# Order of weight stores and weight pieces in the first slot loop, and the layout of the second routing's lane one-hots

### Which function is being tuned?

```python
x = x + 0.5 * ffn(layernorm(x), gate_w, gate_b, bias, w1, b1, w2, b2)
x = x + attention(layernorm(x), Wq, Wk, Wv, Wa, Wb, Wg, Wo, conv_q, conv_k, conv_v, rms_w)
x = x + 0.5 * ffn(layernorm(x), gate_w, gate_b, bias, w1, b1, w2, b2)

# ffn: 8 experts, top 2, hidden width 352
scores = xf @ gate_w.T + gate_b + bias
top_scores, top_idx = top_k(scores, 2)
gates = softmax(top_scores)
comb = sum(one_hot(top_idx, 8) * gates[..., None], axis=1)
h = silu(einsum('td,ehd->teh', xf, w1) + b1)
y = einsum('teh,edh->ted', h, w2) + b2
out = einsum('ted,te->td', y, comb)
```

### What was edited?

- All eight stores move into the first eight turns, and in each turn the piece is issued ahead of the store. The four stores of the first tiles are gone.
- In the first routing the two low pieces between the halves of the slot matmuls move behind them.
- The high part of expert 4 is made in two halves on ScalarE, the second behind the first tile's high part; VectorE's waits follow.
- In the second routing the lane one-hots are laid out with the token tile innermost, compared with a table of the same layout that GpSimd fills. TensorE then reads a one-hot with a step of 16 elements (32 bytes).

```diff
--- before.py
+++ after.py
@@ -66,7 +66,6 @@
 CUTS = [(at, min(CH, FW - at)) for at in range(0, FW, CH)]
 HALVES = ((0, 3 * CH), (3 * CH, FW))
 LATER = OWN + BYPE
-SOON = 4
 LOW_BANKS = (6, 7, 0, 1)
 FIRST_BANKS = {2: 5, 3: 3}
 BY_PE = (2, 5, 8, 11, 14)
@@ -202,7 +201,7 @@
         late = Layout(late_at)
         OHlo, OHhi = [], []
         for at in (lay2, late):
-            OHlo.append(at([2, NT, P], F16))
+            OHlo.append(at([2, NT, P] if at is lay2 else [2, P, NT], F16))
             OHhi.append(at([2, NT, HI_PAD], F16))
         OHtok = [lay2([2, NT, HI_PAD], F16)]
         assert lay2.at <= 0
@@ -248,6 +247,7 @@
         y_last = Layout(-ATT)([2, NT, D])
         rows_last = [lg[1][:, g] for g in range(NCH - 1)] + [x2_tail]
         OHtok.append(lay([2, NT, HI_PAD], F16))
+        lanes = Layout(35400)([P, NT], F16)
         OHgate.append(lay([2, 2 * NT, HI_PAD], F16))
         assert lay.at <= E * FW
 
@@ -323,6 +323,7 @@
         s_count = sem("s_count")
         s_rank = sem("s_rank")
         s_tiles = sem("s_tiles")
+        s_lanes = sem("s_lanes")
         h_xt, h_xh, h_xl = (sem(n) for n in ("h_xt", "h_xh", "h_xl"))
         s_ohs = sem("s_ohs")
         s_inv = sem("s_inv")
@@ -395,26 +396,19 @@
 
             def slot_weights():
 
-                def save(j):
-                    sp.dma_start(w_saved[bass.ds(j, 1), :, :].rearrange("a p w -> p (a w)"),
-                                 wexp[:, bass.ds(j, 1), :].rearrange("p a w -> p (a w)")).then_inc(w_save, 16)
-
                 def turn(j, keep=False):
                     sp.wait_ge(a_lo, j + 1)
+                    sp.dma_start(apiece, att_w[bass.ds(j, 1), :, :].rearrange("a p w -> p (a w)")).then_inc(a_in, 16)
                     if keep:
-                        save(j + SOON)
-                    sp.dma_start(apiece, att_w[bass.ds(j, 1), :, :].rearrange("a p w -> p (a w)")).then_inc(a_in, 16)
-
-                sp.wait_ge(w_ready, OWN)
-                sp.wait_ge(w_low, len(CUTS) * BYPE)
-                for j in range(SOON):
-                    sp.wait_ge(m_xt, 6 + j)
-                    save(j)
+                        sp.dma_start(w_saved[bass.ds(j, 1), :, :].rearrange("a p w -> p (a w)"),
+                                     wexp[:, bass.ds(j, 1), :].rearrange("p a w -> p (a w)")).then_inc(w_save, 16)
+
                 sp.wait_ge(s_slotg, 1)
                 sp.wait_ge(w_ready, E - BYPE)
-                with sp.Fori(0, E - SOON) as j:
+                sp.wait_ge(w_low, len(CUTS) * BYPE)
+                with sp.Fori(0, E) as j:
                     turn(j, True)
-                with sp.Fori(E - SOON, PIECES) as j:
+                with sp.Fori(E, PIECES) as j:
                     turn(j)
 
             def tiles_landed(k, n):
@@ -656,6 +650,7 @@
                     add_out(c - 1, 3)
             for g in range(NCH):
                 std_of(2 * NCH + 1 + g, g)
+            count(lanes, 0, [[1, P], [0, NT]], 0).then_inc(s_lanes, 1)
             slots(1)
 
 
@@ -713,6 +708,9 @@
                 pe.matmul(bank[b][:, 0:w], unscale[:, :], wexp[:, e, at:at + w], start=False, stop=True,
                           skip_group_check=True).then_inc(w_diff, 1)
 
+            def lanes_of(ph, k, t):
+                return OHlo[1][:, k, :, t] if ph else OHlo[0][:, k, t, :]
+
             def route(ph):
                 pe.wait_ge(s_onehot, ph + 1)
                 chosen, summed = (x.rearrange("p a b -> p (a b)") for x in (M8, SC))
@@ -723,19 +721,16 @@
                     for n in range(AHEAD):
                         low_piece(OWN + n // len(CUTS), n % len(CUTS))
                 for k in (0, 1):
-                    if k and not ph:
-                        for n in range(AHEAD, AHEAD + 2):
-                            low_piece(OWN + n // len(CUTS), n % len(CUTS))
                     pe.wait_ge(s_ohs, 2 * ph + k + 1)
                     for t in range(NT):
-                        last = pe.matmul(bank[5][:, 0:SLOT_TILES], OHlo[ph][:, k, t, :], OHtok[ph][:, k, t, 0:SLOT_TILES],
+                        last = pe.matmul(bank[5][:, 0:SLOT_TILES], lanes_of(ph, k, t), OHtok[ph][:, k, t, 0:SLOT_TILES],
                                          start=k + t == 0, stop=k == 1 and t == NT - 1)
                 last.then_inc(s_inv, 1)
 
             def slot_gates(ph, k):
                 pe.wait_ge(s_gates, 2 * ph + k + 1)
                 for n in range(2 * NT):
-                    last = pe.matmul(bank[5][:, KH * P:KH * P + SLOT_TILES], OHlo[ph][:, k, n % NT, :],
+                    last = pe.matmul(bank[5][:, KH * P:KH * P + SLOT_TILES], lanes_of(ph, k, n % NT),
                                      OHgate[ph][:, k, n, 0:SLOT_TILES], start=k + n == 0, stop=k == 1 and n == 2 * NT - 1)
                 if k:
                     last.then_inc(s_slotg, 1)
@@ -798,7 +793,7 @@
                               for a, part in ((hh, 0), (hh, 1), (hl, 0))]).then_inc(m_y, 1)
 
                 if not ph:
-                    for n in range(AHEAD + 2, BYPE * len(CUTS)):
+                    for n in range(AHEAD, BYPE * len(CUTS)):
                         low_piece(OWN + n // len(CUTS), n % len(CUTS))
                 pe.wait_ge(s_route, ph + 1)
                 slot_gates(ph, 0)
@@ -1162,6 +1157,8 @@
                     silu(t + 1, 1 - par)
 
                 first_x_high()
+                if not ph:
+                    half_high(LATER, 1)
                 silu(0, 0)
                 x_high(1, 1)
                 for t in range(2 * PEELED):
@@ -1415,7 +1412,7 @@
             for e in range(OWN, LATER):
                 for i in range(len(CUTS)):
                     low_piece(e, i)
-            split_high(LATER)
+            half_high(LATER, 0)
             slots(0)
             attention()
             attention_end()
@@ -1446,7 +1443,7 @@
 
             def low_cut(e, i):
                 at, w = CUTS[i]
-                v.wait_ge(w_hi, BYPE + 1 + (0 if e == LATER else 2 * (e - LATER) - (1 if at < HALVES[1][0] else 0)))
+                v.wait_ge(w_hi, BYPE + 2 * (e - LATER) + (1 if at < HALVES[0][1] else 2))
                 last = v.scalar_tensor_tensor(wexp[:, e, FW + at:FW + at + w], wstage[:, e % STAGES, at:at + w], WSCALE,
                                               wexp[:, e, at:at + w], ALU.mult, ALU.subtract)
                 if i == len(CUTS) - 1:
@@ -1506,9 +1503,14 @@
                 round_down(hi_f, posf, lo_f)
                 ch(v.tensor_copy(hi16, hi_f))
                 seq(v.scalar_tensor_tensor(lo16, hi_f, -float(P), posf, ALU.mult, ALU.add))
+                if ph:
+                    v.wait_ge(s_lanes, 1)
                 for k in (0, 1):
-                    ch(v.tensor_tensor(OHlo[ph][:, k], lo16[:, k].unsqueeze(2).to_broadcast([P, NT, P]),
-                                       lane16[:, :].unsqueeze(1).to_broadcast([P, NT, P]), ALU.is_equal))
+                    if ph:
+                        ch(v.tensor_tensor(OHlo[1][:, k], lo16[:, k].unsqueeze(1).to_broadcast([P, P, NT]), lanes, ALU.is_equal))
+                    else:
+                        ch(v.tensor_tensor(OHlo[0][:, k], lo16[:, k].unsqueeze(2).to_broadcast([P, NT, P]),
+                                           lane16[:, :].unsqueeze(1).to_broadcast([P, NT, P]), ALU.is_equal))
                     seq(v.tensor_tensor(OHhi[ph][:, k, :, 0:SLOT_TILES], hi16[:, k].unsqueeze(2).to_broadcast([P, NT, SLOT_TILES]),
                                         lane16[:, 0:SLOT_TILES].unsqueeze(1).to_broadcast([P, NT, SLOT_TILES]), ALU.is_equal))
                     last = v.tensor_tensor(OHtok[ph][:, k, :, 0:SLOT_TILES], OHhi[ph][:, k, :, 0:SLOT_TILES],
```

### What did one profiled run look like?

How to read it: one execution, slowest core, us unless ns; L and a number is a source line. 1 busy time by engine, 2 the same in 40 slices (tenths; PEclk the granted TensorE clock), 3 DMA queues, 4 the chain that set the end, 5 groups by cost and what they waited for, 6 DMA issues and landing times.

```text
span 832.8 us, 14074 instructions
## 1 busy us (share of the span) xinstructions
PE 762.7 (92%) x4204; PEld 423.4 (51%) x4205; DVE 609.7 (73%) x1037; ACT 357.9 (43%) x620; POOL 227.6 (27%) x226
## 2 busy tenths in 40 slices
PE   8589898999997998997999999999946999999998
PEld 5346564566663444443444444445524666666663
DVE  6987755566656669999989998897776555555557
ACT  5845333344433436445543654344261333333331
POOL 3213343454532001101201111102002444444431
PEclk9898999999997998999899999999976999999999
DMA  9976957655753701610362120255483673333698
GB/s 315 375 262 241 416 203 292 203 165 164 236 169 99 191 1 52 103 50 1 76 102 26 51 27 12 64 218 88 179 307 120 208 266 113 118 121 113 223 321 301
DMA packets 44955, 137.27 MB, mean 165 GB/s; under 512 B 5488, under 2 KB 5488, under 8 KB 41584
## 3 DMA queue, kind: packets, MB, share of 16 engines
q1 hardware_dynamic: 27536, 86.38, 28.9%
q0 software_dynamic: 17376, 50.34, 22.1%
HBM read 85.32 MB, written 51.38 MB: 164 GB/s over the span
## 4 chain that ended last, share of the span: by engine, by line
PE 72%; DVE 13%; DMA 6%; ACT 4%; issue 2%; POOL 1%; SPq 0%; DVEq 0%; ACTq 0%; POOLq 0%
PE bank L672 58%; PE bank L666 4%; PE bank L790 3%; DMA space<-att_w 3%; DMA space<-xn_rows,slot_src 2%; PE bank L958 2%; PE bank L874 1%; DVE space L1737 1%; PE bank L712 1%; DVE space L1740 1%; DMA space<-x_in 1%; PE bank L783 1%; DVE space L1444 1%; PE bank L892 1%; DVE bst L1438 1%
## 5 line engine op out<-in xcount | busy, mean ns | idle before, releaser
L672 PE MATMUL bank<-space 128*128 (+2 forms) x2742 | 568.5, 360 | 10.8 <-DVE space L1572 5.7
L672 PEld LDWEIGHTS bank<-space 128*128 128x128 f16 (+1 forms) x2742 | 267.7, 98 | 255.7 <-issue 26.4
L597 POOL DMA_INDIRECT y_rows<-space,slot_dst x78 | 84.9, 1088 | 162.6 <-DVE space L1580 162.6
L593 POOL DMA_INDIRECT space<-xn_rows,slot_src x78 | 79.6, 1020 | 114.8 <-PE bank L666 57.1
L1580 DVE TENSOR_SCALAR space<-bank,slot_gate 128x512 f32<-128x512 f32 x78 | 58.5, 750 | 59.7 <-PE bank L672 58.0
L1136 ACT ACTIVATE space<-bank 128x512 f16<-128x512 f32 x76 | 45.3, 597 | 125.0 <-PE bank L666 125.0
L1567 DVE SCALAR_TENSOR_TENSOR space<-bank,space 128x352 f32<-128x352 f32 x78 | 40.8, 523 | 58.0 <-PE bank L672 48.7
L1153 ACT ACTIVATE space<-bank 128x384 f16<-128x384 f32 x78 | 38.2, 490 | 87.6 <-PE bank L790 87.6
L1561 DVE TENSOR_TENSOR space<-bank,space 128x512 f16<-128x512 f32 x76 | 52.5, 690 | 26.4 <-ACT space L1136 26.4
L666 PE MATMUL bank<-ident,space 128*128 128x128 f32 x432 | 65.9, 283 | 4.6 <-DMA space<-xn_rows,slot_src 2.6
L1737 DVE SCALAR_TENSOR_TENSOR space<-space,cang 128x512 f32<-128x512 f32 x84 | 63.0, 750 | 5.4 <-ACT space L1233 3.2
(11 more groups left out here) (210 smaller groups left out, 767.9 us busy)
## 6 DMA issues: line engine op xcount, KB each, us to landing
space<-ffn_w SPq DMA_DIRECT2D x8, 1472.0 KB, 13.6
w_saved<-space SPq DMA_DIRECT2D x8, 1472.0 KB, 8.7
space<-w_saved SPq DMA_DIRECT2D x8, 1472.0 KB, 9.0
xn_rows<-space SPq DMA_DIRECT2D x8, 1024.0 KB, 6.9
space<-y_rows SPq DMA_DIRECT2D x16, 512.0 KB, 6.1
space<-x_in SPq DMA_DIRECT2D x7, 1024.0 KB, 6.6
space<-att_w SPq DMA_DIRECT2D x12, 518.0 KB, 3.9
space<-y_rows POOLq DMA_DIRECT2D x6, 1024.0 KB, 9.3
```

The costliest lines, as they stand in the source:

```text
L593: gp.indirect_dma_start(dst, None, rows, bass.IndirectOffsetOnAxis(ap=index, axis=0)).then_inc(done, 16)
L597: gp.indirect_dma_start(y_rows, bass.IndirectOffsetOnAxis(ap=slot_dst[:, t:t + 1], axis=0), yo[:, t % 2], None).then_inc(y_st[t % 2], 16)
L672: last = pe.matmul(dst, a, b, start=(n == 0), stop=(n == len(terms) - 1))
```

### How fast was the old version?

| | before |
|---|---|
| median of three runs | 834.63 us |
| the profiled execution | 834.6 us, span 832.8 us |
| granted TensorE clock, mean | 0.959 |
| TensorE busy (matmul) | 762.7 us, 92% |
| VectorE busy | 609.7 us, 73% |
| ScalarE busy | 357.9 us, 43% |
| GpSimd busy | 227.6 us, 27% |
| stores of expert weights, issue to landing | 8 of 1472 KB, median 8.7 us |
| attention's weight pieces, issue to landing | 12 of 518 KB, median 3.9 us |
| chain that ended last | TensorE 72%, VectorE 13%, DMA 6%, ScalarE 4% |

### What was expected?

It took TensorE's chain of waits in the first slot loop and VectorE's in both routings as the bound: 4.8 + 1.1 + 1.2 = 7.1 us, rounded down to 6.2, giving 828.4 us, range 825.0 to 832.5.

### Faster or slower?

Run time went down by 1.2%.

The changed kernel takes 823.95 us in the median of four runs (823.26 to 825.66), beside 834.5 us before (832.21 to 835.7): a ratio of 0.988, 95% interval 0.9858 to 0.9902, or about 10.5 us. The two profiled executions took 823.26 and 834.6 us, with spans of 821.4 and 832.8 us, 11.4 us apart. The runs of the experiments have medians of before of their own (835.87 and 836.09 us), so medians are set beside those.

The account below looks back on a forecast made before the run.

Parts of the forecast that it names:

- Its mechanism: First slot loop: early stores delay tile steps through late gathers, 4.5 us, and stores ahead of pieces delay turns, 5.3 us.
- the stores in their new places: First slot loop: eight turns lose 0.5 us each to late gathers, 4 us; 1 us stays in the old stretch.
- waits that overlap: Whole kernel: the summed gain of 7.1 us was rounded down to 6.2 us for these.
- 4.8 us here: First slot loop, moved stores and piece first: 9.8 us lost before, less 5 us still lost, gives this back.
- counter-case: Stores beside gathers cost eight turns 1.76 us each; strided weight loads eat the one-hots' gain: 838 us; slower 0.07.
- the shorter wait for the slot matmuls: First routing: VectorE's 2.13 us wait shrinks without two low pieces; about 1.4 us return, 1.1 us kept.
- The forecast had 1.2 us: Second routing: packed two-byte one-hots save 2.2 us; strided weight loads of slot matmuls and gates lose 1 us.

### Why was the prediction right on the side and too small?

The forecast was 828.4 us, 6.2 us faster, with a range that began at 825.0; the kernel took 823.95 us beside 834.5, about 10.5 us faster, and so fell below the range. Its mechanism was right. Three steps of its sum failed: it charged the stores in their new places 5 us where the traces show about 2.4 us, it had no term for TensorE's clock, which gave 1.4 us, and it took 0.9 us off for waits that overlap, which no trace shows.

**The main cause: stores and pieces.** With the new placement of the stores alone the old kernel took 826.04 us beside 835.87, ratio 0.9886: 9.8 us in the medians. In the traces, where the whole change is 11.4 us between two spans, this part is 7.5 us, two thirds. The forecast had 4.8 us here. It charged each of the eight turns 0.5 us for late gathers, 4 us, and left 1 us in the stretch where four stores had been. The seven turns with a store cost about 0.3 us each (9.7 to 9.8 us against 9.45 without a store), 2.0 us, while those without one took 0.1 us more each than before; the six tile steps of that stretch now take 27.34 us, against 27.0 for six free tiles of 4.5 us and 31.54 before. At these marks the gain is 4.20 us in the tile steps and 2.36 over the pieces, where the forecast had 3.5 and 1.3. Before, stores of 8.7 us each were issued 4.7 to 6.6 us apart there; the DMA engines' share was 0.99, against 0.62 after, and TensorE waited 2.6 us for late gathers, against none after. In turns of 9.7 us the same stores leave the share at 0.84.

**The order within a turn is most of that gain, given eight stores in the turns.** With the store ahead of the piece in all eight turns the changed kernel took 833.61 us beside 835.87: 2.3 us were left of the gain of 10.5. A piece then landed about 7.5 us after its issue instead of about 4, and the turns were 11.07 us apart in the mean instead of 9.74. So moving the four early stores without the exchange bought 3.4 us in the six tile steps (28.11 instead of 31.54 us) and lost 6.7 us from the first piece to the last (115.01 instead of 108.36 us). The forecast read this mechanism rightly from the chain, which held three waits of 7.5 to 7.7 us for a piece. Its counter-case, that stores beside gathers cost every turn 1.76 us in any order, falls: the gathers stood beside the same stores in both kernels. The exchange with the four early stores left in place was not run.

**First routing: the forecast left out the clock.** It took 1.1 us from the shorter wait for the slot matmuls; the up-projection starts 1.64 us earlier, 1.37 us if counted from the routing's first one-hot. Another 1.40 us came from the granted clock. Before, TensorE stood still for 1.70, 0.59 and 1.33 us ahead of the first up-projection, and its twelve matmuls ran at a granted clock of 0.50 (1.2 GHz) in 3.70 us. After, it waited 0.63 and 1.02 us, the clock stayed at 1.00 (2.4 GHz), and they took 2.03 us. Putting only this part back in the changed kernel gave 3.70 us again and 3.0 us more span, 0.6 us of it ahead of this part (826.6 us in the median). Filling the waits of the old kernel with matmuls whose results nobody uses brought them to 1.96 us, and the kernel took 834.15 us beside 836.09, ratio 0.9985, interval 0.9972 to 0.9999. So the waits lowered the clock. Whether their sum or their number decides is open: with the high part of expert 4 made whole ahead of the first tile, TensorE waited 2.29 us in one piece, 2.79 us in all, and kept its clock, and the waits of the old kernel are 3.62 us in all.

The Trainium skill, "TensorE: Matmul & The Clock Gate", the section on the HAM clock gate, says that TensorE falls to 1.2 GHz after idleness and is at 2.4 GHz when kept busy; the trace agrees, with 0.50 and 1.00.

In the second routing the first up-projection takes 3.70 us in both kernels, so some 1.4 us may lie there still, an estimate from what the clock gave in the first routing; no run tried it.

**The split of expert 4's high part carries 1.1 us of the first routing's gain.** The forecast did not price it. With both halves ahead of the first tile, the low part of slot tile 1 came 1.10 us later, and the kernel took 824.63 us; the 0.7 us to the changed kernel's median are inside the scatter.

**Second routing: right in the trace of the stretch, not shown in the medians.** The forecast had 1.2 us. The two one-hots went from 2.29 to 1.23 us each, 2.1 us as expected; the sixteen slot matmuls behind them took 1.19 instead of 0.71 us, and the routing gained 1.20 us up to its first up-projection. Then the gates' second half, thirty-two matmuls on one-hots 32 bytes apart, took 2.11 instead of 1.09 us, and 0.31 us were lost. That leaves 0.9 us. The Trainium skill, "VectorE: DVE Perf Modes", "Mode 2×_1P", asks for 16-bit elements with a step of one, for two results a cycle; the trace agrees, 1.23 us against 2.29. The part was not run alone; its size is read from the traces, and the four kernels with it took 23.56 to 23.58 us from the start of the routing to its first up-projection, the three without it 24.70 to 24.82. Two kernels that differ in this part, both with the stores moved and the first routing as before, took 826.6 us with it and 826.04 without.

**1.56 us between two units of the attention are not the change's.** The instructions there are the same, and the waits ahead of them too (2.74, 0.62 and 0.95 us in both kernels). What differs is the granted clock behind them. A window of TensorE before, then after (busy, clock, DMA share, GB/s):

```profile
core 0: us, PE busy (x), PEclk, DMA share, GB/s
396.00:400.00 4.00, 4.00 (x12) 0.50 0.43 84
```

```profile
388.00:392.00 4.00, 4.00 (x16) 0.78 0.71 201
```

At windows of one microsecond the low stretch adds up to 6.8 us before and 3.4 us after. It was 6.8 us with the stores' part alone and with the store ahead of the piece, and 3.4 us with the first routing put back, with both halves together, and in the old kernel with filled waits. So it goes with no part of the change: the last of these has none of its parts, and the short stretch. Between the two units the time was 26.76 to 26.77 or 25.56 us with the long stretch, and 25.16 to 25.21 us with the short one. So the spans of two single executions can differ by some 1.5 us more or less than the parts explain. The page "TensorE: Matmul & The Clock Gate" of the Trainium skill, in its section on the HAM clock gate, says that the moment of the change of clock depends on where the work falls in a window that runs freely; no run here shows that cause, only the two lengths.

**0.51 us lost at the start of the attention stay open.** From the last piece to the scan of the attention's first unit the three kernels without the second routing's part took 69.58 to 69.95 us, and the four with it 70.07 to 70.58 us. About half of it lies in the last tile step of the slot loop, where TensorE stands still for 0.3 us in the changed kernel with nothing in the profile that it waits for, and not at all before. Whether it comes with that part or by chance no run tells.

### What carries over to other kernels?

In a queue that carries both a small transfer that someone waits for and a large one that nobody waits for, issue the small one first, and space the large ones by at least their own landing time: here the two together were worth 9.8 us in the medians (7.5 of 11.4 us between the spans) without a byte less, and with the small one behind the large one in every turn 2.3 us were left of the whole gain. That the distance counts is read from the traces before and after and was not varied by itself. A median landing time hides this; look at the slowest landing and at the distance between turns. Where TensorE stands in short waits ahead of a burst, price the burst at half clock as well, and count the matmuls that read a new layout with a stride: of the 2.1 us that the layout gave VectorE here, 0.9 remained in the traces and none that shows in the medians.

### What was not expected of the hardware?

- Thirteen added matmuls made the old kernel faster (834.15 against 836.09 us in the medians, ratio 0.9985, interval 0.9972 to 0.9999), since they kept the granted clock at 1.00.
- A wait of 2.29 us in one piece, behind one of 0.50 us, kept the clock, and three of 1.70, 0.59 and 1.33 us, with matmuls between, lost it.
- Behind the same waits in the attention the low clock lasted either 3.4 or 6.8 us, in seven traces, and nothing between.
- One-hots read as weights with a step of 32 bytes cost about 30 ns more for each matmul of 39 columns: 1.19 against 0.71 us for sixteen, 2.11 against 1.09 us for thirty-two.
